# Four layers in one block, the ends of each layer interleaved with the start of the next

### Which function is being tuned?

```python
x = L0(x, ctx)                                  # 20 heads of 8, keys: 512 rows of 256; two softmaxes (first 77 keys, rest)
n = layer_norm(x, ln1); x = x + attn(n, n)      # a1: 20 heads of 64, 256 keys from n itself
n = layer_norm(x, ln2); x = x + attn(n, ctx)    # a2: 20 heads of 64, 512 keys
n = layer_norm(x, ln3)                          # ff
a, gate = split(n @ w1 + b1)
x = x + (a * gelu(gate)) @ w2 + b2
```

### What was edited?

All four layers go into one block, and each layer hands out its steps in parts (`part`, `rest`, `opening`), which `build` puts into one program per engine. The last steps of layer 0 alternate with the first of a1, the last of a1 with the first of a2, and the first rows of the feed-forward layer with the last steps of a2. A layer's weights are loaded and split, and its first rows normalised, during the steps of the layer before it (`opening`). Tensors are placed in SBUF and PSUM by hand (`AT`, `Places`), so that each layer's raw weights have their own place, which other tensors use at other times. In layer 0 the high and low parts of the keys are doubled, the rows `x` are loaded behind all of the first stacking moves, and a1's weights are loaded by SyncE after step 24 of 40. The number of matmuls of each layer is the same. VectorE and GpSimd have an `opening` of the same kind as the one shown, and so has a2. The core of the diff, blank lines left out:

```diff
-def over_batches(eng, body):
-
-    body(0)
+def later_batches(eng, body):
+
     with eng.Fori(1, B - 1) as b:
         body(b)
     body(B - 1)
...
@@ PairedNorm @@
+    def turn(self, g, bank):
+        for qt in range(QT):
+            last = self.nc.tensor.transpose(bank[:, qt * P:(qt + 1) * P], self.xhat[:, qt, g, :], self.ident)
+        return last
+    def scale(self, g, bank):
+        return self.nc.scalar.activation(self.n32[:, g], bank, ACT.Identity,
+                                         scale=self.gains[:, g, 0:1], bias=self.gains[:, g, 1:2])
...
@@ layer 0, SyncE @@
-            load_first(sp)
+            sp.dma_start(ident, dram["ident"]).then_inc(ident_in, 16)
             for group in range(2, GROUPS):
                 stack(0, group)
+            load_first(sp)
...
@@ layer 0, TensorE, in project @@
+            if what == "norm":
+                pe.wait_ge(next_norm.xhat_ready, 1)
+                for i, g in enumerate((0, 1) if m == 0 else (2,)):
+                    last = next_norm.turn(g, pj[:, i * SQ:(i + 1) * SQ])
+                last.then_inc(pj_ready, 1)
+                return
...
@@ a1, ScalarE @@
+        def opening(k):
+            if k == 0:
+                act.wait_ge(loaded[0], 16)
+                high_n(copy, wq, raws["wq"]).then_inc(w_hi, 1)
+            if k == 1:
+                ln.act_xhat(act, 0)
+            if k == 2:
+                for moved in ahead["moved"]:
+                    act.wait_ge(*moved)
+                act.wait_ge(loaded[1], 16)
+                high_n(copy, wk, raws["wk"]).then_inc(w_hi, 1)
+            if k == 3:
+                ln.act_hi(act, 0, nts[0])
+            if k == 4:
+                act.wait_ge(wk_done, 2)
+                act.wait_ge(loaded[2], 16)
+                high_n(copy, wv, raws["wv"]).then_inc(w_hi, 1)
+            if k == 5:
                 for i in range(2):
+                    nc.scalar.activation(sel[:, i, :], ident[:, i:i + 1].broadcast_to([P, P]), ACT.Identity,
+                                         bias=ident[:, D1 + i:D1 + i + 1]).then_inc(sel_set, 1)
...
@@ ff, TensorE @@
+        def first_rows(i):
+            if i == 0:
+                pe.wait_ge(w_done, 2)
+                pe.wait_ge(ln.n_ready, 1)
+                pe.wait_ge(*ahead["v_copied"])
+            if i == 2:
+                pe.wait_ge(*ahead["max_placed"])
+            if i == 4:
+                pe.wait_ge(*ahead["exp_done"])
+            hidden_rows(0, i)
...
@@ ff, TensorE @@
+        def opening():
+            pe.wait_ge(*ahead["exp_of"](ahead["steps"] - 5))
+            ln.pe_transpose(pe, 0)
+        def hand_back():
+            pe.wait_ge(ln.n32_ready, 1)
...
@@ build @@
+        S0, S1, S2 = l0["steps"], a1["steps"], a2["steps"]
+        OPEN, LOAD, FF_OPEN = S0 - 5, 24, S2 - 5
+        block = ctx.enter_context(nc.Block())
+        @block.sync
+        def _(sp):
+            first, own, cross, last = (layer["sync"](sp) for layer in (l0, a1, a2, ff))
+            first["begin"]()
+            for d in range(S0 + l0["v_lag"]):
+                first["step"](d)
+                if d == LOAD:
+                    own["load_weights"]()
+                if d == LOAD + 7:
+                    own["load_small"]()
+            own["load_output_weights"]()
+            own["wait_output"](2)
+            cross["load_weights"]()
+            own["wait_output"](4)
+            cross["load_small"]()
+            own["wait_projected"](S1)
+            cross["load_context"](0)
+            cross["load_contexts"]()
+            last["store"]()
 
+            first, own, cross, last = (layer["tensor"](pe) for layer in (l0, a1, a2, ff))
+            first["begin"]()
+            for d in range(S0):
+                for s in range(4):
+                    first["part"](d, s)
+            for d in range(3):
+                for i in range(2):
+                    first["part"](S0 + d, 2 * i)
+                    first["part"](S0 + d, 2 * i + 1)
+                    own["part"](d, i)
+                own["rest"](d)
+            own["part"](3, 0)
+            first["spread_last"]()
+            own["part"](3, 1)
+            first["output_last"]()
+            own["rest"](3)
+            for d in range(4, S1):
+                own["part"](d, 0)
+                own["part"](d, 1)
+                own["rest"](d)
+            for d in range(2):
+                own["part"](S1 + d, 0)
+                cross["part"](d, 0)
+                own["part"](S1 + d, 1)
+                cross["part"](d, 1)
+                own["rest"](S1 + d)
+                cross["part"](d, 2)
+                cross["part"](d, 3)
+                cross["rest"](d)
+            own["rest"](S1 + 2)
+            for s in range(4):
+                cross["part"](2, s)
+            own["rest"](S1 + 3)
+            cross["rest"](2)
+            for d in range(3, S2 + 1):
+                if d == FF_OPEN + 3:
+                    last["hand_back"]()
+                for s in range(4):
+                    cross["part"](d, s)
+                cross["rest"](d)
+                if d == FF_OPEN + 2:
+                    last["opening"]()
+            for s in range(4):
+                cross["part"](S2 + 1, s)
+                last["first_rows"](s)
+            cross["rest"](S2 + 1)
+            last["first_rows"](4)
+            cross["rest"](S2 + 2)
+            last["turn"]()
+            last["first_output"]()
+            later_batches(pe, last["batch"])
...
-    nc = bacc.Bacc("TRN2", target_bir_lowering=False, num_devices=1)
+    nc = bacc.Bacc("TRN2", target_bir_lowering=False, num_devices=1, dynamic_dma_scratch_size=2048)
```

More of the change, by code:

```diff
@@ new lines, in here, with projected, finished @@
+    def here(g):
+        return 0 <= g < ALL
+    PLAN = {0: ("ip", "text"), 1: ("q", "rest"), 2: (None, None), 3: ("v0", "v1"), 4: ("v2", "v3")}
+    def projected(t, place):
+        if t == ALL - 3:
+            return ("norm", place)
+        b, u = divmod(t, GROUPS)
+        what = PLAN[u][place]
+        return (what, b + 1) if what and 0 <= b + 1 < B else None
+    def finished(t):
+        b, k = divmod(t - 2 * GROUPS + 1, GROUPS)
+        return (("s0", "s1", "s2", "out")[k], b) if k < 4 and 0 <= b < B - 1 else None
@@ new lines, in sync, with tensor, score, turned_scores @@
+        return dict(begin=begin, step=step)
+    def tensor(pe):
+        mm = nc.tensor.matmul
+        def score(g, s):
+            m, u = divmod(g, GROUPS)
+            qt, pair = s // 2, s % 2
+            if s == 0:
+                pe.wait_ge(rounded, g + 1)
+            wait(pe, max_done, 4 * g + s - 1)
+            for h in range(2):
+                rows = slice((2 * pair + h) * ROWS, (2 * pair + h + 1) * ROWS)
+                last = mm(pscores[s % 2][:, h, :], q4[rows, u, qt * P:(qt + 1) * P], k4[rows, u, :],
+                          start=True, stop=True)
+            last.then_inc(score_ready, 1)
+        def turned_scores(g, s):
+            m, u = divmod(g, GROUPS)
+            n, pair = s // 2, s % 2
+            if s == 0:
+                pe.wait_ge(pj_read, pj_uses["turn", g] + 1)
+            wait(pe, exp_done, 4 * g + s)
+            for i in range(2):
+                kt = 2 * n + i
@@ new lines, in weighted_sums @@
+        def weighted_sums(g, half):
+            m, u = divmod(g, GROUPS)
+            if half == 0:
+                wait(pe, px_read, px_uses["sum", g])
+                if m:
+                    pe.wait_ge(pj_read, pj_uses["v3", m] + 1)
+                pe.wait_ge(exp_done, 4 * (g + 1))
+            for kt in (2 * half, 2 * half + 1):
+                for j in range(GROUP):
+                    last = mm(px[j * ROWS:(j + 1) * ROWS, 0:SQ], vs[m % 2][:, kt, GROUP * u + j, :],
+                              probs[g % 2][:, j, kt, :], start=kt == 0, stop=kt == KT - 1)
+            if half == 1:
+                last.then_inc(px_ready, 1)
@@ new lines, in output, with finish @@
+        def output(qt, y):
+            for u in range(GROUPS):
+                last = mm(y[:, qt * C:(qt + 1) * C], ot[:, u, qt * P:(qt + 1) * P], wo[:, u, :],
+                          start=u == 0, stop=u == GROUPS - 1)
+            return last
+        def finish(what, b):
+            wait(pe, px_read, px_uses[what, b])
+            pe.wait_ge(recip_done, b + 1)
+            if b == 0:
+                pe.wait_ge(small_in, 48)
+            spread_recip(int(what[1]), px).then_inc(px_ready, 1)
@@ new lines, in part @@
+        def part(t, s):
+            if here(t):
+                score(t, s)
+            if here(t - T_LAG):
+                turned_scores(t - T_LAG, s)
+            if s in (0, 2) and here(t - V_LAG):
+                weighted_sums(t - V_LAG, s // 2)
+            if s == 1 and projected(t, 0):
+                project(*projected(t, 0))
+            if s == 2 and here(t - 1):
+                turn_max(t - 1)
+            if s == 3:
+                if finished(t) and finished(t)[0] == "out":
```

(126 more changed lines are left out.)

2580 lines of the change are left out of this document (1280 added, 1300 removed), and 23 rows, old and new, of the table AT.

### What does the profiler show before the change?

One profiled execution on the slowest core, in us unless ns is written; L12 is line 12 of the kernel. 1 busy time (PEld: TensorE's weight loads), 2 busy tenths in 40 slices (PEclk: granted clock), 3 DMA queues, 4 the chain that ended last, 5 costly groups with the idle time before them and its releaser, 6 DMA issues. The chain is left out here.

```text
span 1695.9 us, 41168 instructions
## 1 busy us (share of the span) xinstructions
PE 1550.1 (91%) x18128; PEld 1220.5 (72%) x18128; DVE 1033.5 (61%) x1417; ACT 778.9 (46%) x1061; POOL 450.1 (27%) x399
## 2 busy tenths in 40 slices
PE   4999999985899999999589999999999999999678
PEld 3556666543788888887467888788787888787478
DVE  3577777754676777666455555565656555545176
ACT  2466666643454544454344344344444444434133
POOL 3333333202222322222213223232323323323100
PEclk8599999976999999999799999999999999999789
DMA  4332221100200000000201000000010000000100
GB/s 134 114 107 61 60 66 41 37 2 24 87 2 2 2 2 2 2 2 2 73 1 27 2 26 2 26 2 26 2 26 2 21 7 2 2 2 2 42 12 19
DMA packets 26779, 45.52 MB, mean 27 GB/s; under 512 B 7344, under 2 KB 15472, under 8 KB 26224
## 3 DMA queue, kind: packets, MB, share of 16 engines
q1 hardware_dynamic: 26176, 39.03, 7.9%
q10 hardware_dynamic: 432, 3.93, 0.6%
HBM read 29.51 MB, written 1.31 MB: 18 GB/s over the span
## 5 line engine op out<-in xcount | busy, mean ns | idle before, releaser
L1046 DVE TENSOR_REDUCE a_negmax<-a_pscore 128x2 f32<-128x1024 f32 x160 | 195.6, 1223 | 113.0 <-PE a_pscore L821 113.0
L1621 DVE TENSOR_REDUCE l_negmax<-l_pscore 128x2 f32<-128x154 f32 x320 | 203.2, 684 | 66.7 <-PE l_pscore L1326 65.9
L973 ACT ACTIVATE raw_weights<-a_pst 128x1024 f32<-128x1024 f32 x160 | 164.0, 1025 | 164.5 <-PE a_pst L846 163.8
L1508 ACT ACTIVATE l_probs<-l_pst 128x1024 f32<-128x1024 f32 x160 | 163.9, 1025 | 103.3 <-PE l_pst L1341 103.3
L1119 POOL TENSOR_TENSOR raw_weights<-raw_weights 128x512 f32<-128x512 f32 x80 | 106.7, 1337 | 341.4 <-ACT raw_weights L973 341.4
L692 POOL TENSOR_TENSOR a_key_sum<-a_probs 128x1024 f32<-128x1024 f32 x40 | 96.2, 2405 | 240.8 <-ACT a_probs L568 240.8
L870 PE MATMUL a_pj<-a_ct,a_wk 64*128 64x512 f32 x960 | 130.4, 404 | 4.8 <-DVE a_ql L1034 3.8
L625 DVE TENSOR_REDUCE a_negmax<-a_pscore 128x4 f32<-128x1024 f32 x80 | 97.7, 1221 | 57.5 <-PE a_pscore L445 57.5
L1119 POOL TENSOR_TENSOR a_key_sum<-raw_weights 128x512 f32<-128x512 f32 x80 | 102.6, 1285 | 102.7 <-ACT raw_weights L973 102.7
L880 PE MATMUL a_pj<-a_wv,a_ct 128*128 128x256 f32 x960 | 126.2, 288 | 3.1 <-DVE a_kl L1034 3.1
L880 PEld LDWEIGHTS a_pj<-a_wv,a_ct 128*128 128x128 f32 x960 | 118.9, 191 | 3.8 <-issue 2.9
(11 more groups left out here) (212 smaller groups left out, 3348.7 us busy)
## 6 DMA issues: line engine op xcount, KB each, us to landing
l_ct<-in_ctx_t SPq DMA_DIRECT2D x8, 512.0 KB, 4.0
l_k_stack<-l_k_hi SPq DMA_DIRECT2D x64, 64.0 KB, 2.1
a_ct<-in_ctx_t SPq DMA_DIRECT2D x8, 512.0 KB, 4.7
a_ct<-in_ctx_t SPq DMA_DIRECT2D x16, 256.0 KB, 5.2
l_q_stack<-l_q_hi SPq DMA_DIRECT2D x80, 32.0 KB, 1.9
l_x<-in_x_t SPq DMA_DIRECT2D x8, 256.0 KB, 4.1
l_k_stack<-l_k_lo SPq DMA_DIRECT2D x32, 64.0 KB, 2.1
raw_weights<-in_a_wv ACTq DMA_DIRECT2D x1, 1920.0 KB, 11.3
```

Of the source, the lines that this page charges most:

```text
L973: nc.scalar.activation(probs[:, 2 * i:2 * i + 2, 2 * n:2 * n + 2, :], pst[:].rearrange("p h (k q) -> p h k q", k=2), ACT.Exp, scale=SCALE) ...
L1046: nc.vector.tensor_reduce(to, pscore[:], AX.X, ALU.max, negate=True).then_inc(max_done, 1)
L1508: nc.scalar.activation(probs[:, g % 2, 2 * pair:2 * pair + 2, 2 * n:2 * n + 2, :], pst[:].rearrange("p h (k q) -> p h k q", k=2), ACT.Exp, ...
L1621: last = nc.vector.tensor_reduce(to[:, :, k], pscores[s % 2][:, :, keys], AX.X, ALU.max, negate=True)
```

### How long did it take before?

| | before |
|---|---|
| time, median of 3 (us) | 1702.72 |
| profiled execution: its time, its span (us) | 1697.7, 1695.9 |
| TensorE matmul busy | 1550.1 us (91%) |
| TensorE weight load busy | 1220.5 us (72%) |
| VectorE busy | 1033.5 us (61%) |
| ScalarE busy | 778.9 us (46%) |
| GpSimd busy | 450.1 us (27%) |

### Faster or slower?

Change in run time: -2.5%.

| | before | after |
|---|---|---|
| time, median (us) | 1700.58 (1695.05 to 1707.77) | 1659.16 (1655.91 to 1661.26) |
| ratio, 95% interval | | 0.975 [0.971, 0.979] |
| profiled span (us) | 1695.9 | 1658.0 |
| TensorE busy, and its idle time (us) | 1550.1, 145.8 | 1555.3, 102.7 |
| granted clock, mean of the span | 0.947 | 0.951 |

What follows compares the result with a forecast made beforehand. The prediction took TensorE to bound the kernel, idle mainly at three seams between layers; 110 - 15 - 8 - 5 + 3 = 85 us won gave about 1618 us, 8 times in 10 between 1592 and 1652 us.

Steps and rivals of the forecast that it cites:

- TensorE bounds the kernel and idles at three seams: Whole kernel: TensorE busy 91% of the span, idle mainly between layers' blocks; seams of 80, 70 and 65 us, 215 together.
- the waits for the next layer's normalised rows go: First seam: work done ahead removes TensorE's waits of 6.2 us for normalised rows and 4.5 us for their low part.
- If busy time shrinks with the clock once the engine is kept fed, the seams' 133 us of work become 99 us: Three seams: busy 53.5, 41.8 and 37.6 us, shrinking roughly with the clock to about 35, 35 and 29 us.
- The work done ahead costs 5 us a layer, 15 together: Steps given the splits and first normalisation: in-order queues pass delays to TensorE, estimated at 5 us each, 15 subtracted.
- VectorE's load limits the interleaved first seam, 8 us: Interleaved layer 0 and a1: VectorE's own 34.7 us in some 40 us leave little room, costing 8 us.
- The feed-forward layer still has a normalisation and a first gelu behind the seam, 5 us: Feed-forward layer: a first gelu and a normalisation of batch 1 still stand behind it, costing 5 us.
- Loading the rows later wins 3 us at the start: Kernel start: GpSimd waits 27.4 us for stacking moves; loading the rows later may win 3 us.
- the three seams were to win 97 us (110 less 8 and 5): Three seams: with 5% of gaps about 104 of 215 us stay, so at most some 110 us are to be had.

### Why was the prediction wrong?

The measured time is 1659.2 us, 41 us below that of before, where 1618 us and 85 us less were forecast. The direction and the place of the gain were right, the size was half.

*TensorE bounds the kernel and idles at three seams.* Right: everything won is idle time of TensorE there. The three seams, taken between the same steps of both kernels, became 14.1, 16.9 and 24.2 us shorter, 55.2 together. That the waits for the next layer's normalised rows go was right too: at the three seams 10.3, 10.3 and 15.0 us of such waits are gone.

*If busy time shrinks with the clock once the engine is kept fed, the seams' 133 us of work become 99 us.* This is the step that failed by most: 34 us were to come from it, and from step 39 of layer 0 on, the busy time of the three seams fell by 14.8 us. Where the clock rose, matmuls did get faster: behind layer 0's last steps they take 66.2 us at a granted clock of 0.83 after the change, against 75.8 us at 0.72 before, and at the third seam 41.8 us at 0.93 against 46.4 us at 0.77. At the second seam the clock did not rise, and they take 113.9 us at 0.93 against 114.5 us at 0.92. With the layers' steps in turn and all else as in the change, the clock there is 0.97, though the stretch is 5.7 us longer, so the interleaved steps do not keep TensorE fed. And in layer 0's last four steps the change lowered the clock. They ran at full clock before, with 25.4 us of matmuls; beside a1's splits they have a clock of 0.75 and 36.8 us of matmuls, 11.4 us given back. With a1's weight splits moved behind them they are at full clock again. So over the whole span busy time is 1555.3 us after and 1550.1 before.

*The work done ahead costs 5 us a layer, 15 together.* Wrong in size. The last four steps of layer 0 became 12.6 us longer (43.9 for 31.3), the steps of a1 from its 4th to its 37th 5.1 us, a2's last five 15.9 us, 33.6 us together; in the profiles of other kernels with the same program in these stretches it was down to 7.8, 3.5 and 14.8 us. The forecast named the in-order queues but took one figure a layer, from how busy VectorE is. What counted in a2 is the work's place in the queue. VectorE does a weight split when the split comes up in its program, also when it has just idled for 8.0 us and TensorE now waits for what stands behind it, as at the first seam. At a2's 35th step VectorE waits 2.8 us for ScalarE's rounding, subtracts for 1.5 us, and takes the maximum about 4 us late that frees the scores' bank; TensorE pauses for 3.55 us, and its clock is 0.50 for 6.8 us. The Trainium skill, "TensorE: Matmul & The Clock Gate", section "Architectural detail: the array is 16× 32×32, not 1× 128×128", calls ScalarE and VectorE strictly first in, first out; by that rule the order seen in the trace is the only one they can take, and the trace agrees. In layer 0's last steps it was ScalarE that TensorE waited for: 6.0 us in six waits for exponentials, against 4.1 us in five with the splits moved behind these steps.

*VectorE's load limits the interleaved first seam, 8 us.* Not seen. VectorE is busy for 70.0 of the 122.2 us after the change and sat idle for 8.0 us in one piece in the middle of it. It is late, not full.

*The feed-forward layer still has a normalisation and a first gelu behind the seam, 5 us.* About right for what the trace shows of it: TensorE waits 3.8 us for a normalisation there, where it waited 13.3 us before.

*Loading the rows later wins 3 us at the start.* Not decided. The start got 7.9 us shorter by layer 0's 12th step, and 6.4 us were lost again before the 35th, in which two steps ran partly at half clock. But seven profiles with the changed start reached that 12th step between 122.5 and 147.4 us, and the 140.3 us of before lie within. TensorE's wait of 14.9 us for the copy of the keys' low part before is down to 0.3 us, and a new one of 7.2 us for that of the queries stands in the start after, which speaks for the doubled keys rather than for the later rows. It was not tried apart.

Laid out along the terms, in the two profiles: the three seams were to win 97 us (110 less 8 and 5) and won 67.8, that is 55.2 and the 12.6 us of layer 0's last steps, which lie inside the first; the work done ahead was to cost 15 us and cost up to 33.6; the start was to win 3 us and won 1.5. With 2.2 us elsewhere the spans differ by 37.9 us. So 29 of the 47 us that the forecast had too much lie in the seams, 19 of them in busy time that did not shrink, and another 19 in the price of the work done ahead.

**The main cause.** The time fell by 41 us because the next layer's weights and first rows are ready when a layer ends and no engine waits there for the others: without any interleaving the seams are still 44.5 us shorter than before, and interleaving adds about 10. TensorE's waits for normalised rows alone are 39.1 us shorter in that kernel, so most of the 44.5 us is probably the work done ahead; the share of the single block was not tried apart. The time fell by no more because the work done ahead stands in the queues among steps that TensorE needs at once, so that TensorE pauses and its clock falls. For a2's last steps that is shown by moving it: with only the two subtractions of the feed-forward weights on GpSimd instead of VectorE they take 94.0 us instead of 106.1, at full clock, and so in three profiles; the kernel takes 1640.5 us. For layer 0's last steps it is shown as well: with the splits of a1's weights behind them they take 32.4 us at full clock, against 39.1 to 43.9 us in four profiles with the splits among them, but the whole time stays at 1659.4 us, as TensorE then waits for the weights in the seam. Whether another engine for a1's splits helps is not shown. With a1's subtractions on GpSimd too the first seam takes 116.8 us and the kernel 1636.0 us, and with the rounding of its q and k weights there as well 112.0 us and 1634.2 us, while three profiles with the unaltered program took 115.6, 122.2 and 123.8 us for that seam. So of what the forecast had too much, 12.9 us, in a2's last steps and the third seam, come back with the same work on another engine, and the remainder stays open. Not all such waits are of this kind: with the split of a2's first context put two parts later the kernel takes 1663.3 us, since that context is needed at once, and TensorE's wait only moved.

### What carries over to other kernels?

Try work done ahead for a later stage on the engine that the running stage does not wait for, even a slower one: in a2's last steps that won 12.1 us. If it must stand in a busy engine's queue, put it behind what TensorE waits for, and never let it bring a wait of its own to the head of a step. Don't count on TensorE's busy time to shrink with the clock. Here all three seams had full clock in the steps before them, and yet at the second the overlap left it where it was, and at the first the work brought in ahead lowered the clock of the steps that it joined. Count the idle time, and take less of the busy time than the clock alone would give back. And before a few microseconds of one stretch are put down to an edit, look at the same stretch in runs whose program is alike there.

### What did the runs show of the hardware?

Two pauses of TensorE, of 3.55 and 5.43 us, in an otherwise full stretch each brought a granted clock of 0.50 (1.2 GHz) for 6.8 us, from 1.3 and 1.9 us before the pause's end. They came with 4.1 us of longer matmuls in a2's last steps, on top of the 8 us of pauses. In layer 0 the same fall came without any longer wait than 1.1 us. The first row is of the kernel after, from layer 0's step 12 to 13; the second the same step before:

```profile
132.40:144.70 12.30, 11.18 (x82) 7.88 (x78) 5.94 (x10) 4.97 (x7) 2.46 (x4) 0.72 0.12 30
```

```profile
140.30:149.50 9.20, 8.08 (x82) 5.52 (x78) 5.98 (x11) 4.99 (x7) 2.18 (x3) 1.00 0.10 27
```

The step took 12.3 us instead of 9.2. Between steps 12 and 35 of layer 0 the seven profiles of the changed kernels have none to three such falls, always in the step that follows step 12, 17, 22 or 27, that is in the same place of a batch. The one profile of before has none. What in the changed layer 0 brings them was not tried. The clock's lasting rise near the start also came at different times: step 12 began between 122.5 us and 147.4 us after the start. A few microseconds between two kernels therefore say nothing here unless the stretch that they differ in is compared by itself, and in several profiles. The Trainium skill, "TensorE: Matmul & The Clock Gate", section "What's actually happening", says that where the clock first rises is run-variable, and puts it at ±500 ns for matmuls issued back to back. The traces agree that it varies. Its size is another here: up to 25 us between programs alike in that stretch.
